# A scan of 32 steps: drive loaded in two transfers and scaled step by step, loops of two steps, the bulk of the weights held back

## What was changed

The drive comes in two transfers, the first five steps' worth ahead of the loop and the rest behind the first eighth of the weights. The rest of the weights, and the small tables behind them, are issued only when the fourth sum of the first step is closed. GpSimd and VectorE no longer scale the whole drive. ScalarE scales the drive of the next step into a tile of its own (`drive_now`) in stage four of each step, in two activations. TensorE adds that tile to the first sum of the next step with four small matmuls behind the close of the fourth sum, ahead of the addition of `q4` and of the jump; before, it was one matmul with full-width weights, behind the jump. The squares of the norm are summed in stage three rather than in stage two. The loops of VectorE and ScalarE have two steps in their body, that of TensorE one. ScalarE waits for the first weights only after it has issued its two functions of the first sum.

```diff
-STEPS = 1
+STEPS = 2
+PE_STEPS = 1
...
-        drive = sb("drive", [P, T, W])
+        drive = sb("drive", [P, T + 1, W])
...
-        DVE0, ACT0 = 2, 4
+        DVE0, ACT0 = 2, 6
...
-        ACT_AT = numbered("tanh2 sq2 tanh3 sq3 tanh4 sq4 tanh1 sq1 trace norm")
+        ACT_AT = numbered("tanh2 sq2 tanh3 sq3 tanh4 sq4 drive0 drive1 tanh1 sq1 trace norm")
...
-            sp.dma_start(drive[:, 0:T, :], drive_in).then_inc(in_rk, 16)
+            sp.dma_start(drive[:, 0:FIRST + 1, :], drive_in[:, 0:FIRST + 1, :]).then_inc(in_rk, 16)
             for signal, lo, hi in ((in_first, 0, FIRST), (in_attn, FIRST, T)):
+                if lo > 0:
+                    sp.wait_ge(rk_mm, 4)
                 for (dst, _, n), src in zip(PIECES, (wqkv, wo)):
                     sp.dma_start(dst[:, lo * n:hi * n], src.rearrange("p a n -> p (a n)")[:, lo * n:hi * n]).then_inc(signal, 16)
+                if lo == 0:
+                    sp.dma_start(drive[:, FIRST + 1:T, :], drive_in[:, FIRST + 1:T, :]).then_inc(in_drive, 16)
...
             pool.wait_ge(in_rk, 16 * N_RK_IN)
+            nc.gpsimd.memset(drive[:, T, :], 0.0).then_inc(drive_ok, 1)
             nc.gpsimd.tensor_scalar(bias_now, bias_sb, BETA, -ALPHA, ALU.mult, ALU.add).then_inc(bias_ok, 1)
-            pool.wait_ge(bias_ok, 1)
-            driven = drive[:, 0:T, :].rearrange("p t (c b) -> p c t b", c=DC)
-            nc.gpsimd.tensor_scalar(driven[:, 0], driven[:, 0], BETA, bias_now[:, 0:1], ALU.mult, ALU.add).then_inc(drive_ok, 1)
...
             act.wait_ge(in_rk, 16 * N_RK_IN)
+            act.wait_ge(bias_ok, 1)
+
+            def driven(t):
+                for c in range(DC):
+                    cols = slice(c * B, (c + 1) * B)
+                    nc.scalar.activation(drive_now[:, cols], drive[:, ds(t, 1), cols].rearrange("p a b -> p (a b)"), ACT.Identity,
+                                         scale=BETA, bias=bias_now[:, c:c + 1]).then_inc(rk_act, 1)
+
+            driven(0)
...
                         do(sq_sb, made, ACT.Square, scale=STAGE[k - 1])
+                        if loading:
+                            act.wait_ge(in_first, 16 * N_ATTN)
                         if k <= len(PIECES):
                             high(k - 1)
+                    driven(t + 1)
                     act.wait_ge(rk_mm, t * 4 + 4)
...
-            act.wait_ge(in_first, 16 * N_ATTN)
             with act.Fori(0, FIRST // STEPS) as r:
-                steps(r)
+                steps(r, loading=True)
             act.wait_ge(in_attn, 16 * N_ATTN)
+            act.wait_ge(in_drive, 16)
+            act.wait_ge(drive_ok, 1)
...
-            dve.wait_ge(bias_ok, 1)
-            driven = drive[:, 0:T, :].rearrange("p t (c b) -> p c t b", c=DC)
-            ts(driven[:, 1], driven[:, 1], BETA, bias_now[:, 1:2], ALU.mult, ALU.add).then_inc(drive_ok, 1)
-            dve.wait_ge(drive_ok, 2)
...
+                    dve.wait_ge(rk_dve, t * RK_DVE + DVE0)
                     act_was("sq1")
-                    dve.wait_ge(rk_dve, t * RK_DVE + DVE0)
                     do("kap1", stt(kap, sq_sb, CLAMP * CLAMP, q_scaled, ALU.min, ALU.mult))
-                    do("w", tt(w_sb, drive[:, ds(t, 1), :].rearrange("p a b -> p (a b)"), r_sb, ALU.subtract))
+                    act_was("drive1")
+                    do("w", tt(w_sb, drive_now, r_sb, ALU.subtract))
...
-            pe.wait_ge(drive_ok, 2)
...
+            pe.wait_ge(rk_act, 2)
+            add(SUM_BANK[0], "w", drive_now, start=True)
+            with pe.Fori(0, T // PE_STEPS) as r:
...
-                    mm(bank[SUM_BANK[0]][:, 0:W], scale_of["w"], drive[:, ds(t, 1), :].rearrange("p a b -> p (a b)"),
-                       start=True, stop=False, skip_group_check=True)
                     couple(0)
...
-                    pe.wait_ge(rk_act, t * RK_ACT + ACT0)
-                    square_sums(t)
                     add(REST_BANK, "r_in_r", r_sb, start=True)
                     add(REST_BANK, "q1_in_r", q_scaled)
+                    add(SUM_BANK[1], "r_in_2", r_sb, start=True)
                     dve_at("lead2")
-                    add(SUM_BANK[1], "w", lead2, start=True)
-                    add(SUM_BANK[1], "r_in_2", r_sb)
+                    add(SUM_BANK[1], "w", lead2)
...
                     add(REST_BANK, "q2_in_r", q2)
+                    pe.wait_ge(rk_act, t * RK_ACT + ACT0)
+                    square_sums(t)
                     couple(2)
                     close(2)
...
                     close(3)
 
+                    act_at("drive1")
+                    add(SUM_BANK[0], "w", drive_now, start=True)
                     dve_at("q4")
                     add(REST_BANK, "q4_in_r", q4, stop=True).then_inc(rest_mm, 1)
```

More of the change, by code:

```diff
@@ L257, in build @@
         lead2, lead3, lead4 = rk(), rk(), rk()
-        w_sb, r_sb = rk(), rk()
+        w_sb, r_sb, drive_now = rk(), rk(), rk()
         unit_sb = rk_room.take(P + 1)
@@ L316, in build @@
         in_rk, in_unit = sem("in_rk"), sem("in_unit")
+        in_drive = sem("in_drive")
         in_const = sem("in_const")
@@ L526, in _, with steps @@
             act.wait_ge(in_rk, 16 * N_RK_IN)
+            act.wait_ge(bias_ok, 1)
[5 more added lines that the diff above has]
+            driven(0)
             nc.scalar.activation(tanh_sb, q_start, ACT.Tanh).then_inc(rk_act, 1)
             nc.scalar.activation(sq_sb, q_start, ACT.Square).then_inc(rk_act, 1)
-            act.wait_ge(rk_act, 2)
+            act.wait_ge(rk_act, 4)
             act.sem_inc(rk_act, 1)
             nc.scalar.activation(sq_norm, q_start, ACT.Square).then_inc(rk_act, 1)
-            def steps(r):
+            def steps(r, loading=False):
                 for t in (r * STEPS + k for k in range(STEPS)):
@@ L1041, in _, with add @@
             pe.wait_ge(in_rk, 16 * N_RK_IN)
-            pe.wait_ge(drive_ok, 2)
             pe.wait_ge(scale_ok, len(COEFFICIENTS))
-            with pe.Fori(0, T // STEPS) as r:
-                for t in (r * STEPS + k for k in range(STEPS)):
+            def add(to, scale, x, start=False, stop=False):
+                for j in range(QN):
+                    own = slice(j * B, (j + 1) * B)
+                    last = mm(bank[to][own, 0:W], scale_of[scale][:, own], x,
+                              start=start, stop=stop, skip_group_check=True)
+                return last
+            pe.wait_ge(rk_act, 2)
+            add(SUM_BANK[0], "w", drive_now, start=True)
+            with pe.Fori(0, T // PE_STEPS) as r:
+                for t in (r * PE_STEPS + k for k in range(PE_STEPS)):
                     def dve_at(name):
@@ L1050, in act_at @@
                         pe.wait_ge(rk_act, t * RK_ACT + ACT0 + ACT_AT[name])
[L1052 to L1057, removed]
                     def couple(k):
```

## The program it belongs to

```python
def _derivative(q, p, drive, coupling, bias):
    i_couple = jnp.tanh(q) @ coupling.T
    dq = q - q ** 3 / 3.0 - p + drive + i_couple + bias
    dp = EPSILON * (q + ALPHA - BETA * p)
    return (dq, dp)

def _rk4_step(q, p, drive, coupling, bias):
    dq1, dp1 = _derivative(q, p, drive, coupling, bias)
    dq2, dp2 = _derivative(q + 0.5 * DT * dq1, p + 0.5 * DT * dp1, drive, coupling, bias)
    dq3, dp3 = _derivative(q + 0.5 * DT * dq2, p + 0.5 * DT * dp2, drive, coupling, bias)
    dq4, dp4 = _derivative(q + DT * dq3, p + DT * dp3, drive, coupling, bias)
    q_next = q + DT / 6.0 * (dq1 + 2 * dq2 + 2 * dq3 + dq4)
    p_next = p + DT / 6.0 * (dp1 + 2 * dp2 + 2 * dp3 + dp4)
    return (jnp.clip(q_next, -CLAMP, CLAMP), jnp.clip(p_next, -CLAMP, CLAMP))
...
(_, _), q_trace_tbn = jax.lax.scan(scan_fn, (q0, p0), drive_tbn)   # 32 steps, state 32 x 256
...
x = x + _L0_ffn_ref(_L0_cond_ref(cond_2048, cond_2048, x, coupling, bias), ...)
```

## Baseline

| what | before |
| --- | --- |
| time, median of 3 runs | 658.49 us |
| time of the profiled execution | 656.97 us |
| its span | 654.9 us |
| TensorE busy, share of the span | 560.5 us, 86% |
| VectorE, ScalarE, GpSimd busy | 46%, 33%, 19% |
| granted TensorE clock, mean | 0.923 |
| chain that ended last: TensorE; issue; VectorE | 72%; 10%; 8% |
| scaled additions of the scan (L1055) | 5120 matmul records, 109.8 us busy |
| coupling products of the scan (L1067) | 4096 matmul records, 62.4 us busy |
| waits of VectorE for the drive, the load issued at 2.60 us | it starts its step work at 8.74 us |

### Its profile

The page is one execution under the profiler, slowest core; times in us unless marked ns, Lnnn a source line. Parts: engine busy times, 40 slices in busy tenths (PEclk is TensorE's granted clock), DMA queues, the critical chain, the costliest instruction groups (busy, mean ns, idle before and its releaser), DMA issues.

```text
span 654.9 us, 30459 instructions
## 1 busy us (share of the span) xinstructions
PE 560.5 (86%) x12643; PEld 455.4 (70%) x12644; DVE 300.6 (46%) x850; ACT 217.1 (33%) x675; POOL 121.7 (19%) x97
## 2 busy tenths in 40 slices
PE   2899999999696698979877833999999999999992
PEld 2788888888586687879777822466666666666662
DVE  2466666666487838758653265112222222122220
ACT  3344444444453544634632220112212112122120
POOL 1000000000053432514400002022322313213211
PEclk9799999999797898989996665899999999999997
DMA  8300000000400000000040062225655612112113
GB/s 302 139 1 0 0 0 0 0 0 0 170 0 3 1 1 2 2 3 0 1 168 1 1 236 93 73 59 157 200 184 172 220 24 32 18 30 32 16 24 81
DMA packets 21304, 40.03 MB, mean 61 GB/s; under 512 B 1936, under 2 KB 15504, under 8 KB 20880
## 3 DMA queue, kind: packets, MB, share of 16 engines
q1 hardware_dynamic: 16816, 33.53, 14.5%
q0 software_dynamic: 4464, 6.16, 5.6%
HBM read 34.44 MB, written 6.29 MB: 62 GB/s over the span
## 4 chain that ended last, share of the span: by engine, by line
PE 72%; issue 10%; DVE 8%; POOL 3%; ACT 3%; DMA 2%; POOLq 0%; SPq 0%; DVEq 0%; ACTq 0%
PE bank L1311 22%; PE bank L1055 13%; PE bank L1331 10%; PE bank L1067 7%; PE bank L1210 6%; PE bank L1320 3%; POOL work L475 3%; PE bank L1075 2%; DVE split_inputs L852 2%; PE bank L1133 2%; DVE work L818 1%; PE bank L1172 1%; DVE work L813 1%; PE bank L1195 1%; ACT split_inputs L606 1%
## 5 line engine op out<-in xcount | busy, mean ns | idle before, releaser
L1311 PE MATMUL bank<-work 128*128 x368 | 149.0, 549 | 2.0 <-ACT work L680 1.2
L1055 PE MATMUL bank<-work 128*32 128x64 f32 x5120 | 109.8, 227 | 3.2 <-issue 3.2
L1311 PEld LDWEIGHTS bank<-work 128*128 128x128 f32 x368 | 68.9, 194 | 57.7 <-issue 56.3
L475 POOL TENSOR_TENSOR work<-work 128x512 f32<-128x512 f32 x40 | 53.1, 1332 | 259.9 <-DVE work L818 259.9
L1055 PEld LDWEIGHTS bank<-work 128*32 128x32 f32 x5120 | 85.1, 112 | 4.0 <-issue 3.3
L1331 PE MATMUL bank<-work 128*128 x322 | 73.4, 380 | 0.5 <-ACT work L690 0.5
L1133 PE MATMUL bank<-split_inputs,split_weights 128*128 128x256 f32 x480 | 65.6, 299 | 4.4 <-DVE split_inputs L808 3.5
L538 ACT ACTIVATE work<-bank 128x64 f32<-128x64 f32 x256 | 43.3, 221 | 77.7 <-PE bank L1055 77.7
L1133 PEld LDWEIGHTS bank<-split_inputs,split_weights 128*128 128x128 f32 x480 | 63.4, 207 | 5.6 <-issue 4.4
L514 POOL DMA_INDIRECT sum<-work,target_i x23 | 36.4, 1584 | 163.8 <-DVE work L1015 160.8
L1331 PEld LDWEIGHTS bank<-work 128*128 128x128 f32 x322 | 59.4, 190 | 7.9 <-issue 0.8
(11 more groups left out here) (142 smaller groups left out, 581.6 us busy)
## 6 DMA issues: line engine op xcount, KB each, us to landing
work<-w SPq DMA_DIRECT2D x24, 896.0 KB, 6.6
work<-wqkv SPq DMA_DIRECT2D x1, 2688.0 KB, 13.5
work<-wo SPq DMA_DIRECT2D x1, 1792.0 KB, 17.7
drive<-drive_in SPq DMA_DIRECT2D x1, 1024.0 KB, 6.1
normed_rows<-trace SPq DMA_DIRECT2D x1, 1024.0 KB, 11.3
trace<-x_tok SPq DMA_DIRECT2D x1, 1024.0 KB, 5.2
sum<-drive SPq DMA_DIRECT2D x1, 1024.0 KB, 4.7
work<-wqkv SPq DMA_DIRECT2D x1, 384.0 KB, 6.7
```

The costliest lines, as they stand in the source:

```text
L475: tt(rotated(hp), by_head(rope_a[:, hp % ROPE_BUFFERS, :]), by_head(swapped[:, hp % ROPE_BUFFERS, :]), ALU.add).then_inc(rot_ok, 1)
L1055: last = mm(bank[to][own, 0:W], scale_of[scale][:, own], x, start=start, stop=stop, skip_group_check=True)
L1311: last = mm(bank[2 * h + m][:, 0:FH], rows_t[:, c, :], weights(turn, (m * DC + c) * FF + h * FH, FH), start=(c == 0), stop=(c == DC - 1))
```

## On the chip

Change in run time: -1.6%.

| what | before | after |
| --- | --- | --- |
| time, median of 4 runs | 658.58 us (655.52 to 661.29) | 648.06 us (647.22 to 649.2) |
| ratio to before, 95% interval | | 0.984 (0.981 to 0.987) |
| span of the profiled execution | 654.9 us | 647.1 us |
| TensorE's first matmul of the scan | 11.07 us | 7.44 us |
| fourth sum of step one ready (ScalarE's tanh starts) | 20.96 us | 14.42 us |

The change made the kernel 10.5 us faster by the medians. In the profile the scan ends 10.1 us earlier: 7.9 us are there at the end of step two, and the 30 steps behind it give 30 x 0.075 = 2.2 us.

What follows compares the result with a forecast made beforehand. The scan was taken as a chain without slack, so an earlier start moves its end equally. From 658.5 us, 9.5 gained at the start (5 + 3.1 + 1.4), 1 lost in steady steps, 0.5 taken off: 649.5 us, range 645.5 to 653.5.

Steps and rivals of the forecast that it cites:

- TensorE starts earlier: Start of the scan: smaller first drive transfer lands 3.3 us earlier, scaling shrinks to two short activations; together 5 us.
- TensorE's stall in step one: TensorE's 3.16 us in "issue", read as instructions coming in behind the weights; holding the bulk back frees 3.1 us.
- The clock behind the stall: Step two: the stall lets the clock fall to 0.67, 6.10 us against step three's 4.70; another 1.4 us gained.
- 1 us lost: Steady steps: every second step gains 0.09 us, the other loses 0.15; 1 us lost in all.
- The 0.25 us more is VectorE's jump.: VectorE, `qscaled` to `kap1`: 0.49 us against 0.24 before; two steps per body remove the excess in every second step.
- `r` comes 0.15 us later in each step: Steady steps: added additions sit ahead of `q4`, so VectorE's `r` comes some 0.15 us later in each.
- Moving the square sums trades about 0.07 us between two stages.: Steady steps: moving the sums of the squares shifts about 0.07 us from one stage to another.
- a shorter wait of TensorE behind its jump: TensorE behind its loop jump: a shorter wait, for which 0.5 us was taken off the total.
- The strongest way to slower: Later `r` and stage-three squares cost 0.35 us in 32 steps, 11 us; late bulk holds step five 2 us; 662 us.

## Looking back

### Why the prediction was right, and which steps of it missed

I forecast 649.5 us from 658.5: 9.5 us gained at the start of the scan, 0.5 us lost in its steady steps. The median is 648.06 us, inside the range. The direction and the main cause were right, but several steps missed in size, and they offset each other: the start gave 7.9 us, and the steady steps gained 2.2 us. That the total came within 1.5 us is in part luck.

The main cause of the measured outcome is the start of the scan, 7.9 of the 10.1 us by which the scan ends earlier in the trace. TensorE started 3.6 us earlier, and holding the weights back, tried alone in either kernel, moved the end of the scan by 3.2 and 3.7 us, through a shorter stall and the clock behind it. In the terms of my forecast it has three parts, and a fourth that I had not counted.

1. *TensorE starts earlier; forecast 5 us, measured 3.6 us (first matmul at 7.44 instead of 11.07 us).* I had put 3.3 us on the smaller first transfer of the drive and 1.7 us on the scaling of the whole drive that no longer stands ahead of step one. Both were mis-sized. VectorE's first work on the state, which waits for the transfer, moved from 8.74 to 6.20 us, by 2.5 us; with only the one transfer put back it stood at 8.14 us, 1.9 us later than in the changed kernel, and the scan ended 1.7 us later. A sixth of the bytes (160 instead of 1024 KB) did not take a sixth of the time: 3.6 us from issue to landing instead of 6.1. From VectorE's first work to TensorE's first matmul it took 1.24 us instead of 2.33, so the scaling gave 1.1 us. The landing varies: in three profiles with the same large transfer VectorE began at 8.14, 8.74 and 9.68 us, so the transfer's worth is known to about 1 us only.

2. *TensorE's stall in step one; forecast 3.1 us freed, measured 1.5 us (3.16 to 1.62 us).* The mechanism was right. With the bulk of the weights no longer held back, and all else as in the changed kernel, the stall was 3.46 us and the scan ended 3.7 us later. With the hold alone put into the kernel before, the stall fell to 0.66 us and the scan ended 3.2 us earlier. But a part of it is not contention. In the six kernels in which the weights were held back, and whose other data transfers had ended by then, TensorE still went on only 4.7 to 6.0 us after its first matmul, against 7.9 to 8.2 us in the two with transfers at 400 GB/s. What I had as a stall that transfers cause is, as far as the traces show it, a fetch of instructions that they lengthen. The length of the stall alone understates the gain, as the changed kernel also reached it sooner (part 4): from the first matmul to going on it took 5.61 us instead of 7.93. The Trainium skill's page "Runtime: NRT & Kernel Launch", section "Instruction fetch mechanics", says that an engine's instructions are refilled in blocks of 16 KiB by a DMA queue that the sequencer drives, and that the cost of crossing a block is mostly hidden. The trace agrees on the block, one packet of 0.02 MB on an instruction queue 2 to 3 us ahead of TensorE's going on. It differs on the cost, 0.28 to 3.46 us of idle TensorE in step one, and there the measurement decides.

3. *The clock behind the stall; forecast 1.4 us, measured 1.35 us (step two from 5.99 to 4.64 us).* After the stall of 3.16 us the granted clock was 0.50 of full speed (1.2 of 2.4 GHz), and 0.67 over step two; after the stall of 1.62 us it was 1.00. Without the hold it fell to 0.50 again, there for the most part in step one, and step two took 4.96 us. With the hold alone put into the kernel before, step two took 4.72 us at full clock. The Trainium skill's page "TensorE: Matmul & The Clock Gate", section "What's actually happening", has the half-rate clock as the state of an idle array, which activity releases. By that rule the trace agrees behind the stall, 0.50 after 3.16 us without a matmul, but not in the first 7 us, where the row says 1.00 before any matmul had run.

4. *What I did not count, 1.4 us.* From the first matmul to the fourth sum, step one took 6.98 us instead of 9.89. That is 2.9 us less, and the shorter stall is 1.5 of them. Behind the stall it took 1.37 us instead of 1.96 to the fourth sum, 0.6 us less, as these records no longer run at half rate; with the hold alone put into the kernel before, that stretch of the same code took 1.26 us. Ahead of the stall it took 3.99 us instead of 4.77, 0.8 us less. A part of that is the full-width matmul of the drive, 0.69 us, in whose place eight records take 0.44; the rest of it no run took apart. The clock's loss lay on both sides of the end of step one, and I had counted one.

For the steady steps I forecast 1 us lost and 0.5 us given back; they gained 2.2 us. Four steps of it failed.

- *"The 0.25 us more is VectorE's jump."* I took 0.49 us between `qscaled` and the first cubic term, less 0.24 us between the two operations before. But `qscaled` to cubic takes 0.35 us even without a jump, as it has a wait on VectorE's own result; the jump of the kernel before costs 0.14 us. And it grows with the body: 0.12 us with one step in it, 0.21 us with two. With one step in the bodies of VectorE and ScalarE again, the steps took 4.645 us instead of 4.640 and the scan ended at 159.00 us instead of 159.01.

- *"`r` comes 0.15 us later in each step", and the cubic term with it.* `r` did come 0.14 us later. The term behind it came only 0.05 us later, since by the code `qscaled` also waits for ScalarE's square, and I read that as the wait that ended last before. With the drive added behind the jump again, the steps took 0.024 us less and the median was 648.14 us. The place of that addition is worth nothing that the times can show.

- *"Moving the square sums trades about 0.07 us between two stages."* It traded nothing: stage two got shorter by 0.06 to 0.10 us, and stage three stayed at 1.03 to 1.04 us. TensorE had more room ahead of stage three's coupling product than I read. With the square sums put back alone, the steps took 4.722 us, as long as those of the kernel before (4.715). This move is all of the net gain in the steady steps.

- *0.5 us for "a shorter wait of TensorE behind its jump".* No run shows this term: with the addition behind the jump the steps were not longer but 0.024 us shorter.

The strongest way to slower that I named, 0.35 us lost in each step and 2 us at step five, did not come about. The bulk of the weights was issued at 14.41 us and landed at 28.9, not at 12 and 25 as I forecast, about 1 us before the first sum of step five was ready (30.05 us): step five took 4.76 us.

### What to carry to other kernels

Look for the first pass of an engine through its loop: when it stands in "issue" while the queues run full, hold back every transfer that isn't needed yet; here one wait on the DMA queue, put alone into the kernel before, gave 3.2 us, and the transfers then ran under the next three steps with little or no loss. Where several engines take turns, work on the engine that has to be ready at the stage with no room can go to the stage beside it: 0.08 us in a step, for moving four small matmuls. A wait that two producers end moves only by what the later of them moves, so read both before a delay is priced; and price a jump against the same gap without one, inside a body of two steps, rather than against another gap.

### What the runs showed of the hardware that I had not expected

- A jump of VectorE behind the same two operations cost 0.12 us with one step in the loop body and 0.21 us with two.
- TensorE's first pass through its loop takes 4.7 to 6.0 us from the first matmul to the first one behind the stall when the data transfers end before the instruction packet comes, and 7.9 to 8.2 us under 400 GB/s. The stall itself measured 0.28 to 1.62 us in the first case, so its length is no measure of the fetch.
- The records of the first matmuls look like half rate although the row says full speed. The first coupling product of the scan took 0.65 us of TensorE for 32 records at a granted clock of 1.00, as in step two of the kernel before (0.66 us, 0.50), and 0.46 us in the later steps.
- One execution each of two kernels whose code is the same behind the scan took 148.9 and 152.1 us from the scan's end to the last projection. A gain of 2 us at the start can be hidden in a single profile's span, and so the end of the scan was read in each trace.
